# Graph layer in fp32 by split halves: every column tile transposed on VectorE into PSUM, the adjacency read twice, all panels unrolled

### Which function is being tuned?

```python
h = maximum(layernorm(x), 0)                       # x: 8192 x 128
deg_r = sum(adj, axis=1);  deg_c = sum(adj, axis=0)  # adj: 8192 x 8192
out = x + ((adj   / deg_r[:, None]) @ h) @ W_in \
        + ((adj.T / deg_c[:, None]) @ h) @ W_out   # 1 in place of a degree that isn't positive
```

### What was edited?

Every column tile is now transposed by VectorE, two units ahead, from `squares` straight into one of four PSUM banks (`stage`). TensorE has no transposes any more. So `adj` is read once as natural rows (1 MiB loads, a ring of three) and once in full as squares (2 MiB for each 1024 columns, four pieces of 32 partitions, two of them issued by SyncE and two by ScalarE). A run of `squares` is 256 numbers where it was 128. GpSimd makes the row tile's low half for all units. The panel's `h` comes by DMA from a copy in HBM (`h_dram`) in place of VectorE's copies. `out1` has two banks, and the loops over panels are written out.

```diff
+    G = 2 * Q
+    CB = G * P
+    BLOCKS = N // CB
+    HALVES = 2 * BLOCKS
+    STAGES = 4
+    NAT = 3
+    SQ = G * S
...
-        even = sb("even", [P, BUFS, Q, BW])
-        odd = sb("odd", [P, BUFS, Q, BW])
-        squares = sb("squares", [P, BUFS, BW // S, P])
-        col_t = sb("col_t", [P, 2, BW])
+        natural = sb("natural", [P, NAT, Q, BW])
+        squares = sb("squares", [P, 2, I_BLOCKS, SQ])
...
+            def load_natural(n):
+                p, b = n // HALVES, n % HALVES
+
+                wait(sp, row_lo_done, Q * (n - NAT) + Q)
+                sp.dma_start(natural[:, n % NAT], adj_panels[p][:, :, BW * b:BW * b + BW]).then_inc(nat_sem(n)[0], 16)
+
+            def load_squares(g):
+                p, b = g // BLOCKS, g % BLOCKS
+                wait(sp, transposed, G * (g - 1))
+                for a in (0, 1):
+                    col = run_start(b, a)
+                    sp.dma_start(squares[S * a:S * a + S, g % 2], adj_squares[p][:, :, col:col + SQ]
+                                 ).then_inc(squares_loaded[g % 2], 16)
...
+            def load_hp(p):
+                sp.wait_ge(h_stored, 16 * Q * (p // 2 + 1))
+
+                wait(sp, row_used, UNITS * (p - 1))
+                sp.dma_start(hp[:, p % 2].bitcast(F32).rearrange("p q h d -> p q (h d)"),
+                             h_rows[p]).then_inc(hp_loaded[p % 2], 16)
...
         @block.gpsimd
         def _(pool):
...
+            for u in range(TOTAL):
+                pool.wait_ge(row_hi_done, u + 1)
+                nc.gpsimd.tensor_tensor(row_lo[:, u % RING, :], row_tile(u), row_hi[:, u % RING, :].bitcast(F32),
+                                        ALU.subtract).then_inc(row_lo_done, 1)
...
+            def load_squares(g):
+
+                p, b = g // BLOCKS, g % BLOCKS
+                wait(act, transposed, G * (g - 1))
+                for a in (2, 3):
+                    col = run_start(b, a)
+                    act.dma_start(squares[S * a:S * a + S, g % 2], adj_squares[p][:, :, col:col + SQ]
+                                  ).then_inc(squares_loaded[g % 2], 16)
...
+            def transpose_squares(u):
+                slot, n = u // G % 2, S * (u % G)
+                if n == 0:
+                    dve.wait_ge(squares_loaded[slot], 16 * Q * (u // G // 2 + 1))
+                wait(dve, col_lo_done, u - STAGES + 1)
+                nc.vector.transpose(stage[u % STAGES][:, :].rearrange("p (i r) -> p i r", r=S),
+                                    squares[:, slot, :, n:n + S]).then_inc(transposed, 1)
+
+            def split(p, k):
+                u = UNITS * p + k
+                b, q, slot = k // Q, k % Q, u % RING
+                if u + AHEAD < TOTAL:
+                    transpose_squares(u + AHEAD)
+                if p == 0:
+                    make_h(k, "a")
+                dve.wait_ge(col_hi_done, u + 1)
+                nc.vector.tensor_tensor(col_lo[:, slot, :], stage[u % STAGES][:, :], col_hi[:, slot, :].bitcast(F32),
+                                        ALU.subtract).then_inc(col_lo_done, 1)
```

More of the change, by code:

```diff
@@ L50, in gnn_layer_kernel, with run_start, run_rows @@
     BW = Q * P
+    G = 2 * Q
+    CB = G * P
+    W = CB // Q
     PANELS = N // BW
-    BLOCKS = N // BW
-    PAIRS = BLOCKS // 2
+    BLOCKS = N // CB
+    HALVES = 2 * BLOCKS
     TILES = N // P
[L55 to L59, removed]
+    UNITS = G * BLOCKS
+    TOTAL = PANELS * UNITS
     RING = 4
+    STAGES = 4
     AHEAD = 2
     LAST = PANELS - 1
[L63 to L71, removed]
+    NAT = 3
+    SQ = G * S
+    I_BLOCKS = BW // S
+    assert D == P
+    adj_panels = adj.rearrange("(n q p) j -> n p q j", q=Q, p=P)
+    adj_squares = adj.rearrange("(n i r) j -> n r i j", i=I_BLOCKS, r=S)
+    x_rows = x.rearrange("(n q p) d -> n p q d", q=Q, p=P)
+    y_dram = nc.dram_tensor("y_rows", [N, D], F32, kind="Internal").ap()
+    h_dram = nc.dram_tensor("h_rows", [N, 2 * D], F32, kind="Internal").ap()
+    y_rows = y_dram.rearrange("(n q p) d -> n p q d", q=Q, p=P)
+    h_rows = h_dram.rearrange("(n q p) e -> n p q e", q=Q, p=P)
+    def run_start(b, a):
+        return CB * b + SQ * a
+    def run_rows(rows_of, b, a):
+        start = run_start(b, a)
+        return rows_of[start:start + SQ].rearrange("(t m) e -> m t e", m=S)
     ctx = ExitStack()
@@ L166, in wait @@
         def wait(eng, semaphore, value):
-            if not isinstance(value, int) or value > 0:
+            if value > 0:
                 eng.wait_ge(semaphore, value)
[L171 to L186, removed]
@@ L213, in load_pairs @@
[L213 to L238, removed]
@@ L240, in _, with load_x @@
[L240 to L243, removed]
+            def load_x(b):
+                for a in range(Q):
+                    sp.dma_start(run_tiles(x_sb, b, a), run_rows(x, b, a)).then_inc(x_loaded[b], 16)
+            def load_natural(n):
+                p, b = n // HALVES, n % HALVES
+                wait(sp, row_lo_done, Q * (n - NAT) + Q)
+                sp.dma_start(natural[:, n % NAT], adj_panels[p][:, :, BW * b:BW * b + BW]).then_inc(nat_sem(n)[0], 16)
@@ new lines, in load_squares, with store_h @@
+            def load_squares(g):
[5 more added lines that the diff above has]
+                                 ).then_inc(squares_loaded[g % 2], 16)
+            def store_h(b):
+                sp.wait_ge(h_done, 2 * b + 2)
+                for a in range(Q):
+                    sp.dma_start(run_rows(h_dram, b, a), run_tiles(h_words, b, a)).then_inc(h_stored, 16)
@@ new lines, in load_hp, with load_y @@
+            def load_hp(p):
[3 more added lines that the diff above has]
+                             h_rows[p]).then_inc(hp_loaded[p % 2], 16)
+            def load_y(b):
+                wait(sp, out_stored, 16 * Q * b)
+                sp.wait_ge(y_stored, 16 * (2 * b + 2))
+                for a in range(Q):
+                    sp.dma_start(run_tiles(chunk, 0, a), run_rows(y_dram, b, a)).then_inc(y_loaded, 16)
@@ new lines, in store_out @@
+            def store_out(b):
+                sp.wait_ge(cols_added, 2 * b + 2)
+                for a in range(Q):
+                    sp.dma_start(run_rows(out, b, a), run_tiles(chunk, 0, a)).then_inc(out_stored, 16)
+            for a in (0, 1):
+                sp.dma_start(run_tiles(x_sb, 0, a), run_rows(x, 0, a)).then_inc(x_loaded[0], 16)
+            load_natural(0)
+            load_squares(0)
+            load_natural(1)
+            load_x(2)
+            load_natural(2)
+            load_squares(1)
@@ new lines, in _ @@
+            store_h(0)
+            load_hp(0)
+            load_hp(1)
+            for b in range(3, BLOCKS):
+                load_x(b)
+            for p in range(PANELS):
+                for b in range(BLOCKS):
+                    g = BLOCKS * p + b
+                    if g >= 2:
+                        load_natural(2 * g - 1)
+                        load_squares(g)
+                        load_natural(2 * g)
+                    if p == 0 and 1 <= b:
+                        store_h(b)
+                    if 1 <= p < LAST and b == 5:
+                        load_hp(p + 1)
+                    if p == LAST:
+                        if b >= 3:
+                            store_out(b - 3)
+                        if b >= 2:
+                            load_y(b - 2)
@@ L246, in _ @@
+            load_natural(PANELS * HALVES - 1)
+            for b in range(BLOCKS, BLOCKS + 3):
+                store_out(b - 3)
+                if b - 2 < BLOCKS:
+                    load_y(b - 2)
+            sp.wait_ge(out_stored, 16 * Q * BLOCKS)
+            sp.wait_ge(y_stored, 16 * PANELS)
         @block.gpsimd
         def _(pool):
[L248 to L251, removed]
@@ L302, in multiply_units @@
+            pe.wait_ge(w_loaded, 32)
+            for p in range(PANELS):
                 for k in range(UNITS):
-                    unit = UNITS * p + k
-                    b, q, slot = k // Q, k % Q, k % RING
-                    if k == Q and not first:
+                    if p > 0 and k == G:
                         project_panel(p - 1)
-                    if q == 0 and last and b >= 2:
-                        project_chunk(b - 2)
-                    ahead = k + AHEAD
-                    transposes = k % 2 == 0 and not (last and ahead >= UNITS)
@@ L358, in _ @@
-            multiply_units(0)
-            with pe.Fori(1, LAST) as p:
-                multiply_units(p)
-            multiply_units(LAST, last=True)
-            project_chunk(BLOCKS - 2)
+                    if p == LAST and k >= G and k % G in (3, 5):
+                        c = 2 * (k // G - 1) + (k % G == 5)
+                        if c == 0:
+                            pe.wait_ge(rows_added, LAST)
+                        else:
+                            pe.wait_ge(cols_added, c)
+                        project_chunk(c, out1[1 - LAST % 2])
@@ L363, in _, with load_x @@
+                    multiply(p, k)
```

(120 more changed lines are left out.)

342 lines of the change are left out of this document (97 added, 245 removed).

### Where does the old version spend its time?

The page is one execution under the profiler, slowest core; times in us unless marked ns, Lnnn a source line. Parts: engine busy times, 40 slices in busy tenths (PEclk is TensorE's granted clock), DMA queues, the critical chain, the costliest instruction groups (busy, mean ns, idle before and its releaser), DMA issues.

```text
span 2127.5 us, 35325 instructions
## 1 busy us (share of the span) xinstructions
PE 1801.6 (85%) x8448; PEld 1503.3 (71%) x8448; DVE 2061.0 (97%) x2806; ACT 1352.5 (64%) x4152; POOL 795.4 (37%) x610
## 2 busy tenths in 40 slices
PE   5878888888888888888888888888888888888999
PEld 4667776767676776767777677777777777677888
DVE  8999999999999999999999999999999999999999
ACT  4667666666666666666666666666666666666665
POOL 3555333343433434333343433433334343333432
PEclk9899999999999999999999999999999999999999
DMA  9648768777777777776777677677777767777784
GB/s 264 175 143 216 193 193 213 194 200 200 191 199 205 199 197 192 208 204 188 204 194 205 178 218 206 188 202 190 211 198 197 207 184 203 202 202 195 216 250 155
DMA packets 416977, 424.33 MB, mean 199 GB/s; under 512 B 13408, under 2 KB 275808, under 8 KB 416864
## 3 DMA queue, kind: packets, MB, share of 16 engines
q1 hardware_dynamic: 407648, 406.90, 70.6%
q10 hardware_dynamic: 9216, 16.39, 2.2%
HBM read 415.11 MB, written 8.13 MB: 199 GB/s over the span
## 4 chain that ended last, share of the span: by engine, by line
DVE 38%; issue 29%; PE 19%; ACT 10%; ACTq 2%; DVEq 1%; DMA 0%; SPq 0%
DVE row_lo L684 15%; ACT col_hi L442 8%; DVE acc L590 6%; DVE col_t L666 6%; DVE col_lo L690 6%; PE tr L272 4%; PE out2a L326 3%; PE out2b L326 2%; ACT row_hi L431 2%; PE out2a L332 2%; PE out2a L329 2%; DVE chunk L537 1%; PE out2b L332 1%; PE out2b L329 1%; PE out L347 1%
## 5 line engine op out<-in xcount | busy, mean ns | idle before, releaser
L258 POOL TENSOR_TENSOR row_lo<-even,row_hi 128x512 fp32r<-128x512 f32 x302 | 398.6, 1322 | 694.7 <-ACT row_hi L431 694.6
L258 POOL TENSOR_TENSOR row_lo<-odd,row_hi 128x512 fp32r<-128x512 f32 x302 | 396.4, 1314 | 626.4 <-ACT row_hi L431 626.3
L442 ACT ACTIVATE col_hi<-tr 128x512 fp32r<-128x512 f32 x512 | 306.0, 598 | 490.8 <-PE tr L272 490.6
L666 DVE STREAM_TRANSPOSE col_t<-squares 128x512 f32<-128x512 f32 x512 | 587.5, 1147 | 3.0 <-DMA squares<-in_adj 2.6
L272 PE MATMUL tr<-ident,even 128*128 128x128 f32 x2048 | 561.1, 274 | 8.0 <-DMA even<-in_adj 8.0
L690 DVE TENSOR_TENSOR col_lo<-col_t,col_hi 128x512 fp32r<-128x512 f32 x512 | 481.3, 940 | 18.2 <-ACT col_hi L442 11.7
L347 PE MATMUL out<-col_hi,h_hi 128*128 128x512 f32 x1024 | 454.3, 444 | 29.2 <-DVE col_lo L690 29.1
L442 ACT ACTIVATE col_hi<-col_t 128x512 fp32r<-128x512 f32 x512 | 320.6, 626 | 177.9 <-DVE col_t L666 175.6
L272 PEld LDWEIGHTS tr<-ident,even 128*128 128x128 f32 x2048 | 410.4, 200 | 27.7 <-issue 8.0
L349 PE MATMUL out<-col_hi,h_lo 128*128 128x512 f32 x1024 | 409.9, 400 | 0.0
L348 PE MATMUL out<-col_lo,h_hi 128*128 128x512 f32 x1024 | 406.5, 397 | 0.0
(11 more groups left out here) (55 smaller groups left out, 2261.6 us busy)
## 6 DMA issues: line engine op xcount, KB each, us to landing
even<-in_adj SPq DMA_DIRECT2D x128, 1024.0 KB, 5.3
squares<-in_adj SPq DMA_DIRECT2D x512, 256.0 KB, 4.5
odd<-in_adj SPq DMA_DIRECT2D x128, 1024.0 KB, 7.4
rows<-in_x ACTq DMA_DIRECT2D x16, 256.0 KB, 2.8
y_rows<-rows ACTq DMA_DIRECT2D x15, 256.0 KB, 3.3
chunk<-y_rows ACTq DMA_DIRECT2D x15, 256.0 KB, 4.7
out<-chunk ACTq DMA_DIRECT2D x15, 256.0 KB, 2.7
acc<-in_x SPq DMA_DIRECT2D x4, 512.0 KB, 8.6
```

Of the source, the lines that this page charges most:

```text
L258: nc.gpsimd.tensor_tensor(row_lo[:, k % RING, :], row_tile(k), row_hi[:, k % RING, :].bitcast(F32), ALU.subtract).then_inc(row_lo_pool, 1)
L442: nc.scalar.activation(col_hi[:, slot, :], source, ACT.Copy, accum_out=colsum[:, Q * c + tile, bass.ds(p, 1)]).then_inc(col_hi_done, 1)
L666: nc.vector.transpose(col_t[:, k // 2 % 2, :].rearrange("p (t m) -> p m t", t=Q), tile).then_inc(col_t_done, 1)
```

### How long did it take before?

| | us |
|---|---|
| median of three runs | 2129.93 (2127.85 to 2131.04) |
| span of the profiled execution | 2127.5 |
| VectorE busy | 2061.0 (97%) |
| TensorE matmuls busy | 1801.6 (85%) |
| ScalarE busy | 1352.5 (64%) |
| GpSimd busy | 795.4 (37%), 604 subtractions of 1322 and 1314 ns mean |
| share of the DMA engines, mean rate | 0.73 and 199 GB/s between 800 and 1600 us |
| copies of the panel's `h` on VectorE (lines 656, 657) | 28.4 and 42.5 |
| additions into `acc2` on VectorE (line 590) | 81.9 and 81.4 for 241 of 677 and 678 ns |

### What was expected?

VectorE was taken as the bound: 2061 us busy, less 466, 71 and 136, plus 588 for transposes, gives 1976; with 66 us idle, 2042. DMA was put just under it at 1900 to 1970. Predicted 2045 us, between 1950 and 2120.

### Did it help?

The kernel now needs 12.1% more time.

The change makes the kernel slower: 2398.86 us in the median of four runs (2371.67 to 2415.41) beside 2130.48 us, a ratio of 1.1215 with a 95% interval of 1.1154 to 1.1276. The profiled execution took 2371.67 us, with a span of 2369.9 us. VectorE, which was busy for 97% of the span, is busy for 65%; no engine is above 73%, and the DMA engines are occupied nearly all the time.

What follows compares the result with a forecast made beforehand.

Steps and rivals of the forecast that it cites:

- The forecast that the DMA engines move 285 to 295 GB/s in the new kernel: DMA, the other candidate for the limit: about 560 MB at 285 to 295 GB/s take 1900 to 1970 us, just under VectorE.
- The same figure as a rate that the kernel can hold: DMA throughout the kernel: 285 to 295 GB/s, with only short waits of VectorE for squares.
- The rate when full, 273 GB/s: DMA queues before the change: 199 GB/s at a share of 0.73, so about 273 if full; 560 MB would take 2050 us.
- The bytes, 560 MB: DMA traffic: rises by 134 MB for the squares' second half and some 20 MB for h, to about 560 MB.
- VectorE's sum, 1976 us: VectorE's busy time after the change: 2061 - 466 - 71 - 136 + 588 = 1976 us.
- the transposes: VectorE: 512 added transposes at an unchanged median of 1149 ns cost 588 us.
- quicker transposes: VectorE: contiguous runs make transposes much quicker, VectorE falls away and DMA alone sets about 1960 us; one chance in five.
- The other terms: VectorE saves 466 us of row low halves, 71 of h copies, 136 on column low halves; GpSimd rises to about 1350.
- The strongest way to the other side: DMA stays at 273 GB/s, gated loads leave it idle 5%; VectorE waits for squares in every block: 2160 us.
- TensorE only loses work.: TensorE: the change only takes work from it; no time was given.

### Why was the prediction wrong?

It said 2045 us, between 1950 and 2120, from a kernel of 2130; the kernel took 2399 us. It named VectorE as the limit. The limit is the DMA engines, and the main cause is the shape of the second load of `adj`: its pieces write only 32 of the 128 partitions each. With the same bytes, packets, run lengths, queues and waits, but each piece spread over all 128 partitions (the column tiles then hold other numbers, the work on them is the same), the kernel took 1692.31 us at 341 GB/s in place of 2399 us at 243 GB/s. The shape costs 707 us and turns a gain of 20% into a loss of 12%.

- **The forecast that the DMA engines move 285 to 295 GB/s in the new kernel, since half of the traffic now goes in runs of 1 KB and not 512 B.** This step failed and decided the outcome; 243 GB/s was measured. The reason given was the wrong property. Alone on one queue, pieces of 32 partitions moved at 212 GB/s with 512 B runs and at 208 with 1 KB runs; the same 1 KB runs into 128 partitions moved at 338, and natural rows of 2 KB at 370. What counts is which partitions a load writes: loads of 64 partitions moved 32 MiB in 168.63 us at 0 to 63 and in 165.93 us at 64 to 127, but in 99.45 us at 32 to 95. The pieces of the change lie at 0 to 31, 32 to 63, 64 to 95 and 96 to 127, each on one side. The Trainium skill, page "SBUF — State Buffer", section "Door 1: The DMA port swizzle (why `[64,N]` ≈ `[32,N]`)", says that partitions 0 to 31 reach 8 of 16 ports and 0 to 63 no more than these, and gives 196 GB/s for 64 partitions. The runs agree, with 199 GB/s (33.55 MB in 168.63 us). The section "Can I just issue two DMAs to hit both halves?" of the same page of the Trainium skill says that a second one adds 6%. Here two queues with pieces on either side moved 336 GB/s where one queue moved 208; the measurement decides.
- **The same figure as a rate that the kernel can hold.** With nothing but loads in flight, the new mixture of natural rows and narrow pieces moved 287 GB/s on two queues, so the number itself came out, but by luck: pieces on one side of partition 64 are slow by themselves and a second queue on the other side makes up for a part of it, and neither was in the reasoning. The kernel does not hold that rate. There the two queues fall out of step (that the waits for buffers do this is argued, not tested): in 28% of the microseconds between 400 and 1600 us one queue's narrow pieces run alone at 211 GB/s, against 15% in the loads by themselves. With wide pieces the same waits cost next to nothing (1692 us, where pure loads give an estimate of 1679).
- **The rate when full, 273 GB/s, read from 199 GB/s at a share of 0.73.** The share doesn't say what rate is left: it reads 1.0 or more at 208 GB/s and at 370. In loads by themselves the old mixture, with one third of narrow pieces, moved 285 GB/s; the change brought only narrow ones on top.
- **The bytes, 560 MB.** They were 576 MB. The sum starts from the 406.90 MB of SyncE's queue and leaves out some 17 MB on the others; the whole kernel before moved 424.33. At 243 GB/s that is 66 us of the miss.
- **VectorE's sum, 1976 us.** It was too high by 437 us; VectorE was busy for 1539 us. The term that was mis-sized is the transposes, 1176 us for 1024 of them by the old 1149 ns; they took 706 ns, 723 us in all. The old ones read their source with 16 bytes between elements. Run alone, such a source took 1080 ns into the same flat tile that a source with runs of 32 elements fills in 712. I had given quicker transposes one chance in five, from the spread of durations (1100 to 1179 ns), which could only show that GpSimd doesn't disturb them, since all 512 had the same pattern. The other terms held: the column low halves took 673 ns for 675 forecast, GpSimd 1294 us for 1350.
- **The strongest way to the other side, 2160 us by 273 GB/s and 5% idle, with "VectorE waits for squares in every block".** The kind of ending was right, its size and its weight were not. The DMA engines had too little to do in 57 of 1200 us, near the 5%, but the rate was lower. And the engines wait more for natural rows (955 us of ScalarE's idle time) than for squares (240 us of VectorE's): natural loads stand in SyncE's queue with narrow pieces and take 19.6 us to land, 12.6 us with all squares on the other queue.
- **"TensorE only loses work."** True for its work, not for its speed. In the starved kernel it was granted 0.87 of full clock between 400 and 1600 us, where the kernel before had 0.99. Between 1016 and 1020 us, for example, it was busy for 1.78 of 4 us, and in the next 4 us it ran at 0.50, which is 1.2 GHz. With a third of the matmuls left out the kernel took 2325 us, 74 us less, so this is a small part.

What the narrow loads cost by themselves is not the whole difference. From rates of pure loads the kernel would take about 2055 us, an estimate. Of the other 345 us, the stretches in which the queues run out of work explain about 65 (57 of 1200 us with a DMA share under 0.7, at 104 GB/s); in the rest the engines are occupied and narrow pieces of one side run alone too often. With all squares on ScalarE's queue and SyncE free of the wait for transposes the kernel took 2286 us, 113 us less. With a third of the matmuls gone as well it took 2290 us: these stretches then shrink to 11 of 1200 us and nothing more is gained, which again shows that they are not the main part. About 110 us stay open in this arrangement, and so does why the pieces of both queues, when they do run together, move 237 GB/s in the kernel and 302 in pure loads. Whether a fourth natural buffer would keep the queues in step wasn't tried.

That bytes as such are no obstacle is shown twice: 576 MB went through in 1692 us with all engines at work, and with 132 MB of squares left out the kernel took 1632 us, with VectorE busy for 93%.

### What carries over to other kernels?

Before a load is split by partitions, measure or look for its rate in that form, and for the form it would have across all 128 partitions; where it must be split, put pieces on both sides of partition 64 in flight together, and look in the trace whether they really run together once buffers and waits pace them. A rate of loads alone is not yet the kernel's rate (287 and 243 GB/s here). When a change multiplies one kind of traffic, price that kind by itself, not by the average of the mixture and not by the share of the DMA engines. And an operation's duration belongs to its access pattern: a change of pattern makes the old number a guess.

### What did the runs show of the hardware that was not expected?

- One queue loads 64 partitions at 199 GB/s (0 to 63) and 202 GB/s (64 to 127), but at 337 GB/s at 32 to 95: what counts is not the number of partitions.
- Two queues with narrow pieces (32 partitions each) on either side of partition 64 reach 336 GB/s, the rate of 128-partition loads of the same runs (338).
- For such narrow pieces on one queue the run length does not matter (208 GB/s with 1 KB, 212 with 512 B); for 128 partitions it does (338 and 283).
- A VectorE transpose of 128 x 512 fp32 numbers takes 712 ns from runs of 32 elements, 1080 ns from elements 16 bytes apart, and 727 ns into PSUM.
- VectorE, ScalarE, GpSimd and TensorE at work do not slow the loads: 357 GB/s between 400 and 1600 us with wide pieces in the full kernel, 360 GB/s with no engine at work.
